# Attention over a short context: the layer normalisation moves from VectorE to ScalarE

## What was changed

ScalarE makes the normalised tile as Identity(x * rstd + minus_mean), where `minus_mean` holds -mean/std, and does so behind the copy of the transposed probabilities (L571). GpSimd computes -mean and its product with rstd in two more instructions on one column. In GpSimd's step the statistics work now stands ahead of the gather, and the work with gamma, the bias row and beta now stands behind the multiply by 1/sum. VectorE waits for `rstd_done` of the tile before, because GpSimd now reads the mean too. The setup has one more constant, and its semaphore counts are one higher.

```diff
@@ vector, step
-                        if ok(s + 3):
-                            t = s + 3
-                            dve.wait_ge(rstd_done, t + 1)
-                            wait(dve, tx_done, t - 1)
-                            nc.vector.tensor_scalar(xnb[:, odd, :], tile(t), mv[:, odd, 0:1], rstd[:, odd, 0:1],
-                                                    ALU.subtract, ALU.mult).then_inc(xn_done, 1)
...
                         if ok(s + 4):
                             wait(dve, stats_done, s + 3)
+                            wait(dve, rstd_done, s + 3)
@@ scalar, step, behind L571
+                        if ok(s + 3):
+                            t, q = s + 3, 1 - par
+                            act.wait_ge(rstd_done, t + 1)
+                            wait(act, tx_done, t - 1)
+                            nc.scalar.activation(xnb[:, q, :], tile(t), ACT.Identity, bias=minus_mean[:, q, :],
+                                                 scale=rstd[:, q, 0:1]).then_inc(xn_done, 1)
@@ gpsimd, step
-                        if ok(s + 3):
-                            t = s + 3
-                            pool.wait_ge(xn_done, t + 1)
-                            if affine:
-                                nc.gpsimd.tensor_tensor(xnb[:, odd, :], xnb[:, odd, :], ln_gamma, ALU.mult).then_inc(xin_done, 1)
-                            nc.gpsimd.tensor_tensor(tile(t), tile(t), b_row[:], ALU.add).then_inc(bias_done, 1)
-                        if combine and ok(s + 5):
-                            gather(s + 5)
-                        if affine and ok(s + 3):
-                            pool.wait_ge(xin_done, 2 * (s + 3) + 1)
-                            nc.gpsimd.tensor_tensor(xnb[:, odd, :], xnb[:, odd, :], ln_beta, ALU.add).then_inc(xin_done, 1)
                         if ok(s + 4):
                             t = s + 4
                             pool.wait_ge(stats_done, t + 1)
                             wait(pool, xn_done, t - 1)
                             nc.gpsimd.tensor_tensor(rstd[:, par, 1:2], mv[:, par, 1:2], ln_eps, ALU.add).then_inc(eps_done, 1)
-                            pool.wait_ge(eps_done, t + 1)
-                            nc.gpsimd.tensor_tensor(rstd[:, par, 0:1], rstd[:, par, 1:2], minus_half, ALU.pow).then_inc(rstd_done, 1)
+                            nc.gpsimd.tensor_tensor(minus_mean[:, par, :], mv[:, par, 0:1], minus_one, ALU.mult).then_inc(eps_done, 1)
+                        if combine and ok(s + 5):
+                            gather(s + 5)
+                        if ok(s + 4):
+                            t = s + 4
+                            pool.wait_ge(eps_done, 3 * t + 2)
+                            nc.gpsimd.tensor_tensor(rstd[:, par, 0:1], rstd[:, par, 1:2], minus_half, ALU.pow).then_inc(eps_done, 1)
+                            pool.wait_ge(eps_done, 3 * t + 3)
+                            nc.gpsimd.tensor_tensor(minus_mean[:, par, :], minus_mean[:, par, :], rstd[:, par, 0:1], ALU.mult).then_inc(rstd_done, 1)
                         if layer == 0 and ok(s):
                             w1_lo(pool, s)
                         if ok(s):
                             ...   # the multiply by 1/sum, unchanged
+                        if ok(s + 3):
+                            t = s + 3
+                            pool.wait_ge(xn_done, t + 1)
+                            if affine:
+                                nc.gpsimd.tensor_tensor(xnb[:, odd, :], xnb[:, odd, :], ln_gamma, ALU.mult).then_inc(xin_done, 1)
+                            nc.gpsimd.tensor_tensor(tile(t), tile(t), b_row[:], ALU.add).then_inc(bias_done, 1)
+                        if affine and ok(s + 3):
+                            pool.wait_ge(xin_done, 2 * (s + 3) + 1)
+                            nc.gpsimd.tensor_tensor(xnb[:, odd, :], xnb[:, odd, :], ln_beta, ALU.add).then_inc(xin_done, 1)
```

More of the change, by code:

```diff
@@ L116, in flamingo_kernel @@
         eps = small[:, 1:2]
+        minus_one = small[:, 4:5]
+        minus_mean = small[:, 5:7].rearrange("p (q a) -> p q a", q=2)
         eps2 = small[:, 2:3]
@@ L253, in gpsimd @@
                 nc.gpsimd.memset(minus_half, -0.5).then_inc(s_c, 1)
+                nc.gpsimd.memset(minus_one, -1.0).then_inc(s_c, 1)
                 nc.gpsimd.memset(eps, EPS).then_inc(s_c, 1)
                 nc.gpsimd.memset(eps2, EPS * EPS / (1.0 + EPS)).then_inc(s_c, 1)
-                pool.wait_ge(s_c, 8)
+                pool.wait_ge(s_c, 9)
                 nc.gpsimd.affine_select(out=ident[:], in_=ident[:], compare_op=ALU.not_equal, fill=1.0, base=0,
@@ L261, in gpsimd @@
                                         pattern=[[-HD0, H // C]], channel_multiplier=1).then_inc(s_c, 1)
-                pool.wait_ge(s_c, 10)
+                pool.wait_ge(s_c, 11)
                 nc.gpsimd.affine_select(out=mask, in_=mask, compare_op=ALU.is_ge, fill=0.0, base=HD0 - 1,
@@ L265, in gpsimd @@
                 nc.gpsimd.tensor_copy(ident16[:], ident[:]).then_inc(s_c, 1)
-                pool.wait_ge(s_c, 12)
+                pool.wait_ge(s_c, 13)
                 nc.gpsimd.tensor_copy(mask16, mask).then_inc(s_c, 1)
-                pool.wait_ge(s_c, 13)
+                pool.wait_ge(s_c, 14)
                 pool.wait_ge(s_kh, 1)
@@ L296, in tensor @@
                 pe.wait_ge(s_w, 8 * 16)
-                pe.wait_ge(s_c, 9)
+                pe.wait_ge(s_c, 10)
                 for c in range(C):
@@ L346, in vector @@
                 dve.wait_ge(s_kc, 1 + C)
-                dve.wait_ge(s_c, 13)
+                dve.wait_ge(s_c, 14)
                 def v_spread(b):
```

## The program it belongs to

```python
def _layernorm(x, axis=-1, eps=1e-05):
    m = jnp.mean(x, axis=axis, keepdims=True)
    v = jnp.var(x, axis=axis, keepdims=True)
    return (x - m) / jnp.sqrt(v + eps)
...
    x = x + jnp.tanh(g_xattn[0]) * _L0_xattn_ref(_layernorm(x, axis=-1), ctx_1024, ...)
    x = x + jnp.tanh(g_ffn[0]) * _L0_ffn_ref(_layernorm(x, axis=-1), ...)
    x = x + jnp.tanh(g_xattn[1]) * _L1_xattn_ref(_layernorm(x, axis=-1), ctx_1024, ...)   # xn * gamma + beta inside
    x = x + jnp.tanh(g_ffn[1]) * _L1_ffn_ref(_layernorm(x, axis=-1), ...)
...
    # in each attention
    logits = jnp.einsum('bhqd,bhkd->bhqk', qh, k) * scale      # 16 heads, 77 keys
    attn = jax.nn.softmax(logits, axis=-1)
    out = jnp.einsum('bhqk,bhkd->bqhd', attn, v)               # then W_out and a bias
```

## The kernel as it stood

| what | value |
| --- | --- |
| median of three runs | 1364.75 us (1362.62 to 1366.09) |
| span of the profiled execution | 1361.1 us |
| busy share: PE, DVE, ACT, POOL | 84%, 75%, 49%, 47% |
| first attention, start of GpSimd's multiply L623 in two successive tiles | 206.92 and 214.72 us (7.80 us apart) |
| ScalarE's copy of 128 x 256 from PSUM, L577 | 0.37 us |
| normalising on VectorE, L494: 64 instructions | 103.1 us in all; 400 / 2187 / 2341 ns shortest, median, longest |
| VectorE's L482 in the second attention beside the multiply, and clear of it | 2.38 us and 0.47 us |
| PE's transposes L660, both attentions: idle before them | 70.9 us, of which 69.9 us behind VectorE's L502 |

### Profiler output for the unedited kernel

How to read it: one execution, slowest core, us unless ns; L and a number is a source line. 1 busy time by engine, 2 the same in 40 slices (tenths; PEclk the granted TensorE clock), 3 DMA queues, 4 the chain that set the end, 5 groups by cost and what they waited for, 6 DMA issues and landing times. The chain is left out here.

```text
span 1361.1 us, 29482 instructions
## 1 busy us (share of the span) xinstructions
PE 1137.2 (84%) x8900; PEld 903.5 (66%) x8901; DVE 1025.4 (75%) x1803; ACT 666.2 (49%) x1798; POOL 634.2 (47%) x688
## 2 busy tenths in 40 slices
PE   6688878887217999999999999995888898977777
PEld 4466666674116988888988888792666666654333
DVE  4899999979794555555555555367999999977997
ACT  2587777765722232332322332344555555545665
POOL 4666656647732111111122111137888888754540
PEclk9799999997657999999999999998999999988999
DMA  4240000007302211111111121221110111000001
GB/s 160 97 152 1 0 1 0 1 1 249 123 0 81 81 49 46 46 53 48 46 46 50 48 48 47 89 59 31 33 32 24 31 32 32 16 1 1 32 31 62
DMA packets 51179, 67.34 MB, mean 49 GB/s; under 512 B 6708, under 2 KB 41648, under 8 KB 50993
## 3 DMA queue, kind: packets, MB, share of 16 engines
q1 hardware_dynamic: 44209, 47.69, 10.8%
q0 software_dynamic: 6912, 18.88, 5.1%
HBM read 47.95 MB, written 18.61 MB: 49 GB/s over the span
## 5 line engine op out<-in xcount | busy, mean ns | idle before, releaser
L1285 ACT ACTIVATE work<-banks,b_cols 128x256 f32<-128x256 f32 x312 | 131.0, 471 | 299.7 <-PE banks L1223 299.7
L563 ACT ACTIVATE work<-banks,nmax 128x77 f32<-128x77 f32 x1024 | 229.0, 391 | 2.3 <-DVE nmax L475 2.2
L1223 PE MATMUL banks<-work,region_a 128*128 128x256 f16 x1872 | 225.6, 274 | 0.9 <-DVE work L1296 0.9
L1238 PE MATMUL banks<-region_b,work 128*128 x1872 | 223.3, 273 | 0.0
L678 PE MATMUL banks<-region_b,work 128*128 128x256 f16 x1920 | 221.2, 273 | 1.9 <-DVE x_res L512 1.9
L678 PEld LDWEIGHTS banks<-region_b,work 128*128 128x128 f16 x1920 | 188.4, 98 | 24.3 <-DVE work L502 1.5
L1223 PEld LDWEIGHTS banks<-work,region_a 128*128 x1872 | 183.9, 98 | 23.8 <-issue 1.2
L1238 PEld LDWEIGHTS banks<-region_b,work 128*128 128x128 f16 x1872 | 181.5, 98 | 20.3
L1303 DVE CAST work<-work 128x512 f16<-128x512 f32 x156 | 66.3, 425 | 151.4 <-ACT work L1285 151.4
L571 ACT ACTIVATE work<-banks 128x1280 f16<-128x1280 f32 x64 | 79.3, 1239 | 179.2 <-PE banks L660 178.9
L1190 POOL COPY idx_ring<-slot_token 128x2 int32 (+1 forms) x41 | 7.5, 184 | 333.6 <-PE banks L1212 307.0
(11 more groups left out here) (219 smaller groups left out, 1811.7 us busy)
## 6 DMA issues: line engine op xcount, KB each, us to landing
ys<-work SPq DMA_DIRECT2D x39, 256.0 KB, 2.1
region_a<-in_L_ffn_W SPq DMA_DIRECT2D x31, 256.0 KB, 2.9
region_b<-in_L_ffn_W SPq DMA_DIRECT2D x7, 1024.0 KB, 8.3
x_res<-in_x SPq DMA_DIRECT2D x4, 1024.0 KB, 11.2
xs<-region_b SPq DMA_DIRECT2D x8, 512.0 KB, 3.7
out<-x_res SPq DMA_DIRECT2D x8, 512.0 KB, 2.9
wkv_early<-in_L_xattn_w_kv SPq DMA_DIRECT2D x6, 256.0 KB, 3.4
work<-xs,idx_ring POOLq DMA_INDIRECT x80, 2.8
```

Source lines behind the costliest of these rows:

```text
L563: nc.scalar.activation(S[:, par, h * SK:(h + 1) * SK], pS[:, b, at:at + SK], ACT.Exp, bias=nmax[:, par, h:h + 1], scale=softmax_scale).the ...
L1223: last = nc.tensor.matmul(banks[:, b, (f % 2) * TT:(f % 2) * TT + TT], wA[:, bass.ds(e, 1), o:o + P].rearrange("p a m -> p (a m)"), xgT[:, ...
L1238: last = nc.tensor.matmul(pY[:, s, :], hh[:, b, ph, k, s * P:(s + 1) * P], wB[:, bass.ds(e, 1), o:o + D].rearrange("p a m -> p (a m)"), st ...
L1285: nc.scalar.activation(hf[:, b % 2, k * TT:(k + 1) * TT], banks[:, b, k * TT:(k + 1) * TT], ACT.Gelu, bias=b1f[:, bass.ds(e * FC + (2 * b ...
```

## Forecast, written ahead of the run

VectorE was taken to set the pace in both attentions, with ScalarE and PE next in the first: 1364.75 - 20 (first attention) - 8 (second) + 1 (starts), about 1338 us, 8 times in 10 between 1318 and 1356.

## On the chip

The kernel needs nearly the same time, 0.34% more.

Over 20 runs each, the changed kernel takes 1367.09 us (1363.45 to 1372.54), the kernel before 1362.93 us (1360.61 to 1366.83). The ratio is 1.0034, with a 95% interval of 1.0023 to 1.0045: slower by a third of a per cent, where 1338 us had been forecast.

What follows compares the result with a forecast made beforehand.

Steps and rivals of the forecast that it cites:

- In both attentions VectorE sets the pace.: Both attentions: VectorE bounds the kernel, busy 79.57 of 80 us and 97.63 of 100, against PE's 65.44 and 90.01.
- About 1.9 of 7.80 us per tile off VectorE: First attention: normalising, mostly held by GpSimd's multiply, moves to ScalarE and frees about 1.9 us of VectorE's 7.80 per tile.
- A new period near 7.1 us: First attention: ScalarE and PE together set the new period; 0.7 us by some 30 tiles gives about 20 us.
- the allowance for order and hand-overs: First attention: time for stalls above ScalarE's about 6.0 plus 0.4 us per tile, giving a period near 7.1 us.
- I expect 0.25 us by 30 tiles, about 8 us: Second attention: a small gain, since PE is at 90% and little more than a twentieth is open.
- L494 costs only 0.40 us: Second attention: VectorE's normalising is short, as the hold by GpSimd falls on L482 (2.38 us), which stays.
- The strongest way to the other side: GpSimd's chain delays second attention's multiply, PE waits half a microsecond more per tile; first gains almost nothing: 1378 us; slower 0.07.
- The start of each attention gives back a microsecond or so: Start of both attentions: ScalarE normalises only when its setup work is through, counted as +1 us.

## Review

### Why the prediction was wrong

**The main cause.** The change gained 30 us in the first attention and lost 30 us in the second. The loss comes from one move in GpSimd's order: the gather of the next tile's expert rows was put behind the wait for the current tile's statistics. The rows then land late, and GpSimd's multiply by 1/sum, behind the gather in the same order, starts late too, so that VectorE's addition of the rows first waits for them and is then held beside the multiply. With only the gather put back ahead of that wait, the changed kernel took 1329.41 us instead of 1367.09. With only the gather moved in the kernel before, that kernel took 1390.93 us instead of 1362.66. With the gather moved behind two more instructions of the changed kernel, that one took 1383.66 us. How the loss divides between the late rows and the late multiply was not separated; in this last run the multiply came a little sooner behind the statistics (4.03 us, from 4.26) and the rows later, and the period still grew from 10.22 to 10.80 us, so the late multiply is not all of it.

**"In both attentions VectorE sets the pace."** Right for the kernel before: 79.57 of 80 us and 97.63 of 100 us busy.

**"About 1.9 of 7.80 us per tile off VectorE" in the first attention.** Right for this instruction. L494, the normalising on VectorE, was mostly held time: 2187 ns in the median, 400 ns clear of GpSimd's multiply. The instruction that took its place beside the multiply, the low part of the transposed probabilities (L499), reads one operand from PSUM and kept its 1.48 us, as forecast. The Trainium skill, "SBUF — State Buffer", section "Who interferes with whom", says that VectorE and GpSimd take turns at a shared port pair, that a VectorE instruction takes part if it uses both ports or has two SBUF inputs, and that one with at most one SBUF input, outside the two-port modes, does not. The trace agrees for the addition of expert rows, with two inputs in SBUF (0.47 us alone, 2.32 to 2.45 us beside the multiply), and for L499, with one (1.48 us in both cases). Part of the 1.9 us came back in another place: the scaled maximum of 128 x 4, which now meets a subtraction of GpSimd, takes 0.70 us where it took 0.13.

**"A new period near 7.1 us", 20 us** in the first attention. Too small: 6.54 us, and 30.1 us by the residuals. With the change in the first attention alone the kernel took 1332.03 us, 30.6 us less. The term that was mis-sized is the allowance for order and hand-overs. The count from the profile was 6.0 + 0.4 = 6.4 us for ScalarE, and 0.7 us was added for stalls that didn't come. The allowance should have been about 0.1 us: ScalarE ran 79.19 of 80 us, one instruction overlapping the next.

**"I expect 0.25 us by 30 tiles, about 8 us" in the second attention.** Wrong in sign, and this is the step that failed. The forecast did see that the gather "now stands behind the wait for the statistics, which eats its slack", but it counted only GpSimd's slack and never asked who wants the rows, and when. VectorE's addition wants them at the start of the next step. From issue to landing a gather takes 2.8 us in the median, and two are issued one behind the other. Behind the statistics, the first rows came 1.5 us too late. Then the additions, the residual and the next statistics followed, which release the next gather: a loop of 10.3 us per tile, where the period before was 9.0. The term that had been counted as a gain of 0.25 us per tile measured a loss of 0.97 us, 30.1 us in all.

**"L494 costs only 0.40 us" in the second attention.** That was read from one tile. Between 1040 and 1180 us of the kernel before, 16 instructions of L494 took 19.97 us, 1.25 in the mean. In the tile ahead of the one that was read, the hold fell on L494 and not on the addition:

```profile
1101.95 0.47 DVE L482 SCALAR_TENSOR_TENSOR x_res<-work,topw,x_res 128x256 f32 x1
1102.34 2.33 DVE L494 TENSOR_SCALAR work<-x_res,mv,rstd 128x256 f32 x1
```

One of the two is held in either tile, so the conclusion that the hold would stay when L494 leaves was right: it then falls on the addition.

**The strongest way to the other side** was that GpSimd's chain through the gather delays its multiply in the second attention, so that PE's transposes wait for the multiply. The first half came true: the multiply starts 4.26 us behind the statistics, where it was 2.59. The second half did not: the transposes wait for VectorE's L499 (23.1 us between 1000 and 1100 us), and the multiply had ended 2 us before them. What the late multiply delays is VectorE's addition of the rows, which stands ahead of L499. And the first attention, which this way had gaining almost nothing, gained 30 us.

**"The start of each attention gives back a microsecond or so", +1 us.** Not borne out. The first residual of the first attention came at 78.0 us before and at 77.6 after. In the second attention it is 60.2 us from the first statistics to the first residual before (902.4 to 962.6), and 60.2 us with ScalarE normalising and the gather ahead of the wait (869.8 to 930.0); in the changed kernel it is 63.2 us (870.8 to 934.0).

**What moving the normalising is worth in the second attention.** Nearly nothing even with the gather in its place. With ScalarE normalising in both attentions and the gather ahead of the wait the kernel took 1329.41 us; with the change in the first attention only, 1332.03 us. Per tile it is 8.71 against 8.80 us. In the tile looked at, VectorE's freed 0.40 us came back in full: the second addition now waits 0.22 us for the first, which the normalising used to stand between, and takes 0.65 us instead of 0.47 beside GpSimd's multiplication by gamma. The forecast's 0.25 us per tile was too high here too.

**The last microseconds.** The two attentions cancel, yet the median is 4.2 us higher, and the profiled executions differ by 5.3 us (1361.1 and 1366.4). Of these 5.3 us, 1.5 have accrued at the last residual (1235.3 and 1236.8 us). The other 3.8 us come in the low-rank block, whose instructions are unchanged: VectorE is busy there for 107.0 us in both, and the mean granted clock in four stretches of 30 us or so is 0.95, 0.93, 0.89 and 0.97, where it was 0.83, 0.99, 1.00 and 0.97. From the last residual to the end it is 129.6 us in the changed kernel and 125.4 to 126.1 us in the other five traces. Whether the clock makes the difference stays open.

### What to carry to other kernels

When an instruction that starts a transfer changes place in an engine's order, follow the transfer to who needs it: write down the time from the new release through issue and landing to the consumer, and from the consumer back to the release. If that closes a loop, its length is a floor for the period, however idle the engines are. Note also what stands behind the issue in the same engine's order, since it moves back by the issue's own time: here GpSimd's multiply did, and VectorE is held beside it. And read the two stages of a kernel that share a function apart: here one function had a gain of 30 us in one use and a loss of 30 us in the other, and the total showed neither.

### What the runs showed of the hardware that was not expected

- The hold between the engines can fall on very small instructions. VectorE's scaled maximum of 128 x 4 took 128 ns in the mean before and 702 ns after the change, both between 150 and 230 us in the first attention, where it now meets GpSimd's 1.16 us subtraction on the expert weights. In one tile it ran from 205.91 to 206.59 us, to the end of that subtraction at 206.56. It cost little if anything: ScalarE, busy for 79.19 of 80 us, set the pace there.
- The hold between GpSimd and VectorE works in both directions. Where VectorE's addition started first (1115.85 us), the multiply that came at 1116.01 us took 2.43 us instead of 2.25.
- ScalarE's neighbours in order overlap, so that durations that add up to more than the period fit in it, here in the first attention: 3.58 + 0.76 + 0.76 + 1.24 + 0.59 + 0.36 = 7.29 us in 6.54 us.
